# A row of scaling factors, spread over the partitions by DMA or by the tensor engine

## The edit

The vector engine writes the 2048 factors, scaled, to a [128, 16] tile. The sync queue writes it to DRAM in node order and waits for it; then a transfer reads the row into all 128 partitions. That now stands ahead of the copy of the matrix in the same queue. A second such read is issued when convolution 4 is complete. The diagonal blocks, the matmuls with ones and the copies out of PSUM go, for the full graph alone; the smaller graphs keep theirs.

```diff
+            def row_scale_in(done):
+                sp.dma_start(dn_row[0], row_scale_dram.partition_broadcast(P)).then_inc(sem(done), 16)
+
+            sp.wait_ge(sem("row_scale"), 1)
+            sp.dma_start(row_scale_dram.rearrange("(t p o) -> p t o", p=P, o=1), row_scale[:, :].unsqueeze(2),
+                         allow_slow_non_contiguous=True).then_inc(sem("row_scale_out"), 16)
+            sp.wait_ge(sem("row_scale_out"), 16)
+            bk.wait_full(sp, "csum1")
+            row_scale_in("row_scale_in")
 
             sp.dma_start(diag_col[:, :].unsqueeze(2), diagonal(adj), allow_slow_non_contiguous=True).then_inc(sem("diag_in"), 16)
             sp.dma_start(unit_dram, adj).then_inc(sem("unit_copy"), 16)
...
-            for q in range(4):
-                bk.wait_full(sp, "dnrow0b", q)
+            bk.wait_full(sp, "conv4", 0)
+            row_scale_in("row_scale_back")
+            bk.wait_full(sp, "dnrow3", 0)
             sp.dma_start(catw, cat_w.rearrange("(a c) o -> c a o", a=2)).then_inc(sem("catw_in"), 16)
...
-            for q in (0, 2):
-                dn_row_out(0, "dnrow0", [q])
-                hT_out("hT1", 1.0 / S, [q, q + 1])
-                dn_row_out(0, "dnrow0", [q + 1])
+            hT_out("hT1", 1.0 / S)
...
                     V.tensor_scalar(dny[:, :], dn[0][:, :], SY, None, ALU.mult).then_inc(sem("dny"), 1)
+                    V.tensor_scalar(row_scale[:, :], dn[0][:, :], 1.0 / (S * SY), None, ALU.mult)\
+                        .then_inc(sem("row_scale"), 1)
...
-            dn_blocks(0, "dnrow0")
...
-                        bk.wait_read(dve, stage_dn, q)
+                        dve.wait_ge(sem("row_scale_back"), 16)
...
-                if g == 5:
-                    dn_blocks(0, "dnrow0b")
...
             product("prod1", x_ready(1), None, [(lambda: None, both)], hooks={
-                (0, 1): [lambda: repeat_dn(0, "dnrow0", [0]), lambda: h_transposed_chunk(1, 0),
-                         lambda: h_transposed_chunk(1, 1), lambda: repeat_dn(0, "dnrow0", [1])],
-                (0, 2): [lambda: repeat_dn(0, "dnrow0", [2]), lambda: h_transposed_chunk(1, 2),
-                         lambda: h_transposed_chunk(1, 3), lambda: repeat_dn(0, "dnrow0", [3])]})
+                (0, 1): [lambda: h_transposed_chunk(1, 0), lambda: h_transposed_chunk(1, 1)],
+                (0, 2): [lambda: h_transposed_chunk(1, 2), lambda: h_transposed_chunk(1, 3)]})
...
-                            elif kind == "dnrow0b":
-                                repeat_dn(0, "dnrow0b", i)
```

More of the change, by code:

```diff
@@ L119, in graph_stack_kernel @@
         at_dram = {l: nc.dram_tensor(f"a{l}T_rows", [NL[l], NL[l]], F32).ap() for l in (1, 2)}
+        row_scale_dram = nc.dram_tensor("row_scale_rows", [N0], F32).ap()
         dny_dram = nc.dram_tensor("node_scale", [N0, 1], F32).ap()
@@ L250, in graph_stack_kernel @@
         vals = sb("vals", [P, 16])
+        row_scale = vals
         rank = [sb(f"rank{l}", [P, TL[l]]) for l in range(3)]
@@ L269, in between @@
                     4: {0: [("rankrow", 0)], 1: [("rankrow", 1)]},
-                    5: {2 * q: [("dnrow0b", q)] for q in range(4)}}[g].get(n, [])
+                    5: {}}[g].get(n, [])
         def nat_in_pooling(l, t):
@@ L288, in graph_stack_kernel @@
         bk.plan("prod1", 4, accs)
-        for q, stage in enumerate(["dnrow0", "hT1", "hT1", "dnrow0"] * 2):
-            bk.plan(stage, 1, first=(0, 0, 1, 1, 2, 2, 3, 3)[q])
+        bk.plan("hT1", 4)
         bk.plan("out1", 4)
@@ L309, in plan_gcn @@
                             bk.plan(f"nat{GL[g]}_{i[0]}_{i[1]}", 1)
-                        elif kind == "dnrow0b":
-                            bk.plan("dnrow0b", 1, first=i[0])
                         else:
@@ L385, in graph_stack_kernel @@
             "deg_root": [(l, 1) for l in levels], "dn": [(l, 1) for l in levels],
-            "dn_blocks": [("dnrow0", 16), ("dnrow1", 8), ("dnrow2", 4), ("dnrow3", 2), ("dnrow0b", 16)],
+            "dn_blocks": [("dnrow1", 8), ("dnrow2", 4), ("dnrow3", 2)],
             "unit": [(l, TL[l]) for l in (1, 2, 3)], "pay_out": [(l, 16) for l in levels],
@@ L864, in dn_row_out @@
                 for q in chunks or range(QL[l]):
-                    copy_out(stage, q, dn_row[l][:, q * CW[l]:(q + 1) * CW[l]], aux(stage, q)[:, 0:CW[l]],
-                             scale=1.0 / (S * SY) if l == 0 else 1.0)
+                    copy_out(stage, q, dn_row[l][:, q * CW[l]:(q + 1) * CW[l]], aux(stage, q)[:, 0:CW[l]])
             def natural(l, rt, q):
@@ L897, in conv @@
                             natural(l, *i)
-                        elif kind == "dnrow0b":
-                            dn_row_out(0, "dnrow0b", i)
                         elif kind == "dnrow":
@@ L1251, in scaled @@
                 def scaled(q):
-                    bk.wait_read(dve, stage_dn, q)
+                    if l:
+                        bk.wait_read(dve, stage_dn, q)
+                    else:
+                        dve.wait_ge(sem(stage_dn), 16)
                     bk.wait_full(dve, f"conv{g}", q)
@@ L1339, in pooling @@
                 bk.read(V.tensor_copy(perm[l][:, :], aux(f"perm{l}")[:, 0:TL[l + 1]]), f"perm{l}")
-            conv(0, "dnrow0")
+            conv(0, "row_scale_in")
             pooling(0)
@@ L1432, in _ @@
                 conv(g + 1, f"dnrow{l}")
-            conv(6, "dnrow0b")
+            conv(6, "row_scale_back")
             def add_unet(q):
```

## What the kernel has to compute

```python
def _gcn(x, A, W, b):
    Ah = A + 2.0 * jnp.eye(n)
    deg = Ah.sum(axis=1)
    dn = jnp.where(deg > 0, jax.lax.rsqrt(d_safe), 0.0)
    An = dn[:, None] * Ah * dn[None, :]
    return An @ (x @ W) + b
...
x = x + _L0_gnn_ref(h, adj)        # message sums over adj.T
x = x + _L1_gnn_ref(h, adj, W, b)  # adj @ h, dense, relu
x = x + _L2_gnn_ref(...)           # U-net: convolutions 0..6, three poolings
x = x + _L3_gnn_ref(h, adj, w)     # adj @ h, dense
```

## Where the time went without the edit

| what | before |
|---|---|
| median of 3 runs | 732.22 us (731.09 to 735.08) |
| the profiled execution's own time | 733.99 us |
| its span in the profile | 732.3 us |
| TensorE matmuls busy | 695.8 us, 95% |
| VectorE busy | 256.9 us, 35% |
| ScalarE busy | 215.8 us, 29% |
| mean granted TensorE clock, share of full speed | 0.981 |
| share of the chain of waits: PE, DVE, ACT, DMA | 82%, 6%, 5%, 4% |

### One profiled run, no edit

One profiled execution on the slowest core, in us unless ns is written; L12 is line 12 of the kernel. 1 busy time (PEld: TensorE's weight loads), 2 busy tenths in 40 slices (PEclk: granted clock), 3 DMA queues, 4 the chain that ended last, 5 costly groups with the idle time before them and its releaser, 6 DMA issues.

```text
span 732.3 us, 9880 instructions
## 1 busy us (share of the span) xinstructions
PE 695.8 (95%) x3577; PEld 376.0 (51%) x3577; DVE 256.9 (35%) x689; ACT 215.8 (29%) x424; POOL 168.7 (23%) x156
## 2 busy tenths in 40 slices
PE   8999999999998989899999999996999899999998
PEld 4555564465544655444444446553545544444445
DVE  4776775043259643100000001141212335354601
ACT  4866633121117733101000002343204241022301
POOL 3999900000004417121011000011400371000000
PEclk9999999999999999999999997997999999999999
DMA  9656189999200872478455014358573697096702
GB/s 323 219 184 229 59 342 403 346 345 341 63 0 2 296 285 81 115 209 173 107 143 143 29 30 156 142 191 286 175 256 119 185 378 274 8 370 268 280 1 58
DMA packets 83910, 139.38 MB, mean 190 GB/s; under 512 B 37928, under 2 KB 63424, under 8 KB 80288
## 3 DMA queue, kind: packets, MB, share of 16 engines
q1 hardware_dynamic: 75936, 107.53, 44.2%
q0 software_dynamic: 7936, 31.34, 12.1%
HBM read 101.34 MB, written 48.00 MB: 204 GB/s over the span
## 4 chain that ended last, share of the span: by engine, by line
PE 82%; DVE 6%; ACT 5%; DMA 4%; issue 2%; POOL 1%; DVEq 0%; ACTq 0%; POOLq 0%; SPq 0%
PE ps L1871 23%; PE ps L1569 17%; PE ps L1526 8%; PE ps L1754 5%; PE ps L1950 4%; PE ps L1459 4%; PE ps L1522 4%; PE ps L1466 3%; PE ps L1685 3%; PE ps L1703 2%; PE ps L1555 2%; ACT mid L924 1%; DMA a_rows<-big 1%; DMA big<-adj_unit,perm 1%; PE ps L1645 1%
## 5 line engine op out<-in xcount | busy, mean ns | idle before, releaser
L1871 PE MATMUL ps<-big 128*128 (+1 forms) x768 | 168.4, 382 | 4.5 <-DVE big L1361 2.5
L1569 PE MATMUL ps<-big,mid 128*128 128x512 f16 (+1 forms) x576 | 127.8, 380 | 1.6 <-DVE mid L1085 1.2
L1871 PEld LDWEIGHTS ps<-big 128*128 (+1 forms) x768 | 75.3, 98 | 95.5 <-issue 7.2
L782 ACT ACTIVATE mid<-ps 128x512 f32<-128x512 f32 (+2 forms) x49 | 27.7, 590 | 237.7 <-PE ps L1871 141.2
L1569 PEld LDWEIGHTS ps<-big,mid 128*128 128x128 f16 (+1 forms) x576 | 56.3, 98 | 68.8 <-issue 5.0
L1102 DVE SCALAR_TENSOR_TENSOR big<-ps,big 128x512 f16<-128x512 f32 x64 | 41.9, 686 | 23.1 <-ACT big L818 22.8
L1466 PE MATMUL ps<-ident,ones 128*128 128x512 f16 x181 | 46.5, 400 | 3.5 <-POOL plus_s L635 2.5
L1484 PE MATMUL ps<-big 128*128 128x512 f16 x192 | 47.4, 390 | 2.2 <-DMA big<-adjT_part 2.2
L1526 PE MATMUL ps<-mid 128*128 128x512 f32 x96 | 49.1, 594 | 0.0
L665 POOL TENSOR_TENSOR mid<-mid 128x2048 f32<-128x2048 f32 x10 | 45.3, 4528 | 0.0
L1387 DVE TENSOR_TENSOR mid<-mid 128x1024 f32<-128x1024 f32 (+1 forms) x6 | 6.8, 1136 | 105.1 <-POOL mid L685 105.1
(11 more groups left out here) (217 smaller groups left out, 812.6 us busy)
## 6 DMA issues: line engine op xcount, KB each, us to landing
big<-adjT_part SPq DMA_DIRECT2D x16, 2048.0 KB, 12.3
adjT_part<-big SPq DMA_DIRECT2D x8, 2048.0 KB, 22.2
mid<-in_adj SPq DMA_DIRECT2D x12, 1024.0 KB, 4.8
res<-in_adj SPq DMA_DIRECT2D x4, 1024.0 KB, 4.8
a1T_rows<-mid SPq DMA_DIRECT2D x8, 512.0 KB, 2.6
a_rows<-big SPq DMA_DIRECT2D x8, 512.0 KB, 3.4
x_nat<-in_x SPq DMA_DIRECT2D x4, 256.0 KB, 5.9
features<-mid SPq DMA_DIRECT2D x1, 1024.0 KB, 27.3
```

The lines of the kernel that those rows point to most:

```text
L782: bk.read(nc.scalar.activation(dst, src, ACT.Copy, **kw), stage, i)
L1569: ins = T.matmul(ps[:, q, :], xx[:, k, :], atp[j][:, k, q * 512:(q + 1) * 512], start=start and n == 0, stop=stop and n == len(pairs) - 1, ...
L1871: ins = T.matmul(ps[:, bk.bank(f"sel0_{c}_{half}"), :], sel_b[c % 3][jb][:, k, :], sel_l[jl][:, k, half * 512:(half + 1) * 512], start=sta ...
```

## Expected

The tensor engine was taken to set the time at both changed places; 4.4 us from the first product's stops and 3.4 us from the sixth convolution, 7.9 us off 732.2, gave 724.4; predicted 724.5 us, range 721 to 729.5.

## Measured

Change in run time: -1.3%.

| what | before | after |
|---|---|---|
| median | 732.83 us (4 runs, 731.09 to 735.08) | 723.39 us (4 runs, 721.19 to 725.78) |
| ratio after to before | | 0.9873, 95% interval 0.985 to 0.9897 |
| a second measurement (6 runs beside 16 of before) | 732.37 us | 723.97 us, ratio 0.9893, 0.9871 to 0.9916 |
| the profiled execution's own time | 733.99 us | 723.07 us |
| its span in the profile | 732.3 us | 721.3 us |

The time fell by 9.4 us in the first measurement and by 8.4 us in the second (difference of medians); 7.9 us were forecast.

The account below looks back on a forecast made before the run.

Parts of the forecast that it names:

- The two stops in the first product: First product, full graph: stops of 3.22 and 2.95 us keep only 0.87 us of transposes, together 4.4 us saved.
- The sixth convolution: Unbroken tensor work there loses four spreading products of 0.86 us, 3.4 us saved.
- The sum: Savings in the first product and sixth convolution total 7.9 us off 732.2, giving 724.4 us.
- The danger on the queue: Sync queue: matrix copy waits for the scattered write, ends 10 to 25 us later within nearly 50 us slack; gathers unmoved.
- The strongest way to a slower kernel: Write crawls behind matrix stores, copy starts 60 us late, gathers slide about 10 us net: 735 us; slower 0.04.
- The second read: Second row transfer can hide in the whole sixth convolution, though it shares DMA engines with gathers of kept rows.

## Review

### Why the prediction was right

**The main cause is tensor time.** The change takes eight spreading products of 0.86 us, 6.9 us, out of a chain that the tensor engine sets. Shown by putting products of that size back into the changed kernel, in their old places and with nothing else of the old scheme: its time went from 723.4 to 731.3 us, 0.9998 of the kernel before (0.9977 to 1.0019), while the vector engine's blocks, the waits for them and the scalar engine's copies stayed away and the new transfers stayed in. That is 7.9 us back for 6.9 us of products; the two times come from different measurements, each with an interval of 1.5 to 1.7 us to either side, so the difference is not resolved. The Trainium skill, page "FP8 and Floating Point Precision", section "TensorE Precision Notes", says that a true fp32 matmul takes four passes through the array; the trace agrees: a spreading product, f32 and 512 columns wide, takes 0.86 us at 2.4 GHz, four times the 0.22 us of an f16 product of that width (36 of them in 7.93 us in the same stage, with the products put back).

**The two stops in the first product.** Before, the first product halted twice, for 3.22 and 2.95 us, each time for two spreading products, a wait for their diagonal blocks and eight transposes. The forecast took everything but the transposes off, 2.35 and 2.08 us, 4.4 together. In the trace after, the stops are eight transposes of 0.87 us each, and everything behind them starts 4.5 us earlier. With only the first row read from DRAM, and the one for the last convolution still spread by products, the kernel took 727.5 us beside 732.1, 4.6 us less. About 3.4 us of that is product time (four of 0.86 us); the rest, 1.0 us of the forecast's 4.4, is what was left of the wait for diagonal blocks, which the transposes only partly filled. With the products alone put back, a stop lasted 2.59 us instead of 3.22 and 2.95, which leaves the same 1.0 us. That rest is read from the traces alone, the timed runs do not resolve 1 us.

**The sixth convolution.** There the forecast read 0.86 us for the one spreading product between two groups of four matmuls and multiplied by four. The trace shows 3.4 us gained across it (the lead grows from 7.5 to 10.9 us), and the kernel with only the second row read from DRAM took 728.5 us beside 732.4, ratio 0.9955 (0.9936 to 0.9974).

**The sum.** The terms add: 0.9942 with the first row alone read from DRAM and 0.9955 with the second alone make 0.9897, and the whole change measured 0.9873 and, with more executions, 0.9893. The forecast was 724.5 us and the medians were 723.4 and 724.0 us. The first measurement was 1.5 us better than the sum of 7.9 us; the second, with 8.4 us, did not repeat that. Its interval, 0.9871 to 0.9916, is 1.6 us wide to either side, so no second cause is needed, but one of up to 1.5 us is not excluded.

**Why the profiles differ by more.** The two spans differ by 11.0 us. Of those, 2.4 us were gained between 451 and 464 us, where the kernels do the same work; the granted clock was 0.70 there in the execution before and 1.00 in the one after. The kernel with only the second row read from DRAM gains 2.3 us there against the same execution, though nothing near is edited in it either. The kernel before with its copy of the matrix held back was also profiled at a low clock there, 0.64 and 0.75, but over the timed executions of the second measurement the two kernels have the same mean clock, 0.988, so the low clock is not put down to the kernel. Of traces of single executions, only the steps at the edited places are the change's.

**The danger on the queue.** The forecast named one ordering risk: the sync queue waits until the 2048 factors are written to DRAM, word by word, before it issues the copy of the matrix, which the gathers after the first pooling need. It allowed 10 to 25 us of delay and nearly 50 us of slack. The copy ended 12.3 us later, at 202.1 us, and the first gather came at 234.8 us. The delay has two parts, visible in the DMA columns: between 138 and 145 us the engines moved 440 GB/s before and 0 GB/s after, because nothing but 2048 single words was under way, and the read of the row then took up to 5.2 us more. The Trainium skill, page "DMA: Bandwidth & Descriptors", section "Rules for kernel authors", says that a transfer whose last dimension is not contiguous becomes one descriptor per element; the trace agrees, with 2096 more packets under 512 B (40024 against 37928), for 2048 words and 48 packets that the trace does not name. The strongest way to a slower kernel, a copy that starts 60 us late and costs 10 us net (by the forecast's own terms 724.4 + 10 = 734.4 us, where it says 735), did not come about; it started 21.4 us late (145.7 against 124.3), and as the bytes ahead of it had to drain anyway it lost only 12.3. A delay that outlasts the slack was not tried.

**The second read.** The second read of the row, for the last convolution, was expected to share the engines with gathers and to hide in the sixth convolution. It took 10.5 us to land instead of 5.2 us for the first one, and landed at 609, before the sixth convolution's matmuls began at 611.8 us. Nothing in the list of waits behind 600 us names it. With only this row read from DRAM, and the first still spread by products, the tensor engine did wait 1.0 us for a read of kept rows that ran beside it; whether the row's read delayed that one was not tested.

### What to carry to other kernels

Where the tensor engine sets the time, small helper products count in full: read their length between two neighbouring pieces of the chain, and price a stop by all that leaves it, the waits included, less what must stay. A value computed once and needed in all partitions can go through DRAM, if its consumer is late enough; then the price is paid by whatever stands behind it in the queue, so compare the new end of that transfer with its first reader. To show that removed work was the cause, put work of the same size back without its surroundings.

### What was not expected of the hardware

A write of only 8 KB in single words left the DMA engines at 0 GB/s (share 0.07) for 7 us, from 138 to 145 us, since the queue waited for it with nothing behind. The same holding back without such a write moved the copy's end by 1.7 us only, from 189.8 to 191.5. Both are read from one execution each.
